# Turning token rows and router logits by transposes, and reordering the front of a fused conditioning and MoE kernel

**Profile.** One profiled execution on the slowest core, in us unless ns is written; L12 is line 12 of the kernel. 1 busy time (PEld: TensorE's weight loads), 2 busy tenths in 40 slices (PEclk: granted clock), 3 DMA queues, 4 the chain that ended last, 5 costly groups with the idle time before them and its releaser, 6 DMA issues.

```text
span 146.7 us, 2793 instructions
## 1 busy us (share of the span) xinstructions
PE 135.4 (92%) x808; PEld 113.7 (78%) x808; DVE 102.3 (70%) x269; ACT 69.9 (48%) x160; POOL 66.6 (45%) x80
## 2 busy tenths in 40 slices
PE   5997999989898979999799999999999999999870
PEld 3337687868587768999699999999999978888650
DVE  1301669998849997876789888977577653158892
ACT  4003737999536454346344455468443432017910
POOL 0600000000787787767646775776577677100000
PEclk9999999999999999999999999999999999999998
DMA  2823999988945566778776564454442222399924
GB/s 32 295 57 85 236 240 285 354 280 268 364 160 147 179 178 188 207 214 266 244 237 206 172 253 185 174 218 179 174 153 108 107 88 95 89 380 419 391 79 143
DMA packets 23741, 29.81 MB, mean 203 GB/s; under 512 B 4112, under 2 KB 20496, under 8 KB 23600
## 3 DMA queue, kind: packets, MB, share of 16 engines
q1 hardware_dynamic: 19632, 19.86, 41.0%
q0 software_dynamic: 3120, 8.52, 17.9%
q10 hardware_dynamic: 976, 1.26, 2.6%
HBM read 17.58 MB, written 6.42 MB: 164 GB/s over the span
## 4 chain that ended last, share of the span: by engine, by line
PE 58%; DVE 16%; DMA 12%; issue 5%; POOL 4%; DVEq 1%; SPq 1%; ACT 0%; ACTq 0%; POOLq 0%
PE up_ps L1011 15%; PE down_ps L1027 10%; PE down_ps L926 9%; PE gate_ps L913 5%; PE gate_ps L964 5%; POOL store_t L451 4%; PE up_ps L913 4%; DMA raw<-in_L_ffn_we 3%; PE down_ps L989 2%; DMA store_t<-y_of,token_i 2%; DMA itok_rows<-in_itok_B 2%; DMA g<-in_L_cond_weights,cond_idx 2%; DVE raw L803 2%; PE gate_ps L848 1%; DMA store_t<-cond_of 1%
## 5 line engine op out<-in xcount | busy, mean ns | idle before, releaser
L451 POOL DMA_INDIRECT store_t<-y_of,token_i x32 | 32.1, 1004 | 41.3 <-DVE token_i L714 28.6
L458 POOL DMA_INDIRECT result<-store_t,back_i x32 | 31.3, 978 | 12.9 <-DVE store_t L796 7.1
L796 DVE SCALAR_TENSOR_TENSOR store_t<-down_ps,valid,store_t 128x256 f32 x47 | 21.5, 458 | 9.3 <-DVE store_t L796 5.6
L1027 PE MATMUL down_ps<-w,gt 128*128 x94 | 24.4, 381 | 0.0
L1011 PE MATMUL up_ps<-w_hi,x_hi 128*128 x78 | 23.6, 303 | 0.9 <-DVE x_lo L762 0.9
L1011 PE MATMUL up_ps<-w_lo,x_hi 128*128 x78 | 21.9, 281 | 0.0
L1011 PE MATMUL up_ps<-w_hi,x_lo 128*128 x78 | 21.9, 281 | 0.0
L555 ACT ACTIVATE gt<-down_ps 128x256 f32<-128x256 f32 (+1 forms) x24 | 9.1, 380 | 21.5 <-PE down_ps L989 21.5
L1027 PEld LDWEIGHTS down_ps<-w,gt 128*128 128x128 f32 x94 | 16.2, 190 | 1.9 <-issue 0.5
L563 ACT ACTIVATE sil<-up_ps 128x256 f32<-128x256 f32 (+1 forms) x24 | 9.1, 379 | 15.7 <-PE up_ps L1011 12.2
L1011 PEld LDWEIGHTS up_ps<-w_hi,x_hi 128*128 128x128 f32 x78 | 14.8, 189 | 1.1 <-issue 1.1
(11 more groups left out here) (161 smaller groups left out, 237.6 us busy)
## 6 DMA issues: line engine op xcount, KB each, us to landing
xt<-store_t SPq DMA_DIRECT2D x43, 128.0 KB
raw<-in_L_ffn_we SPq DMA_DIRECT2D x30, 128.0 KB, 3.5
w<-in_L_ffn_we SPq DMA_DIRECT2D x4, 512.0 KB, 6.8
w_lo<-result SPq DMA_DIRECT2D x4, 512.0 KB, 6.4
raw<-result SPq DMA_DIRECT2D x4, 512.0 KB, 6.5
acc<-in_x SPq DMA_DIRECT2D x2, 512.0 KB, 4.7
y_of<-store_t ACTq DMA_DIRECT2D x1, 1024.0 KB, 6.1
out<-acc SPq DMA_DIRECT2D x3, 256.0 KB, 2.1
```

The costliest lines, as they stand in the source:

```text
L451: pool.indirect_dma_start(xs[:, j, :], None, y_of, bass.IndirectOffsetOnAxis(ap=token_i[:, j:j + 1], axis=0),).then_inc(tile_in[j % TT], 16)
L458: pool.indirect_dma_start(result, bass.IndirectOffsetOnAxis(ap=back_i[:, j:j + 1], axis=0), merged[:, j, :], None,).then_inc(result_out[j ...
L796: dve.scalar_tensor_tensor(out=into, in0=out_ps[n % 2][:, h, :], scalar=valid[:, it:it + 1], in1=into, op0=ALU.mult, op1=ALU.add).then_inc ...
L1027: last = pe.matmul(out_ps[b][:, h, :], gt[:, b, h, :], w2_of(experts[2 + h]), start=True, stop=True)
```

**Timings so far.**

| what | us |
|---|---|
| median of three runs | 148.55 (147.72 to 149.01) |
| the profiled execution's own time | 148.46 |
| its span in the profile | 146.7 |
| PE (TensorE matmul) busy | 135.4 |
| DVE (VectorE) busy | 102.3 |
| ACT (ScalarE) busy | 69.9 |
| POOL (GpSimd) busy | 66.6 |
| gathers of token rows (L451), 32 | 32.1 busy, 41.3 idle before them |
| granted TensorE clock, mean share | 0.997 |

**Reference program.**

```python
def cond(x, conditions, weights):            # x (32, 32, 256), weights (200, 32, 32)
    w = weights[conditions]
    return jnp.einsum('bct,bcd->bdt', x, w)

def ffn(x, w_router, we1, we3, we2, ws1, ws3, ws2):   # T = 1024 tokens, D = 256, E = 16, H = 128, HS = 512
    xt = x.reshape(T, D)
    probs = jax.nn.softmax(xt @ w_router, axis=-1)
    top_w, top_i = jax.lax.top_k(probs, 4)
    top_w = top_w / jnp.sum(top_w, axis=-1, keepdims=True)
    cw = jnp.zeros((T, E)).at[jnp.arange(T)[:, None], top_i].add(top_w)
    g = jax.nn.silu(jnp.einsum('td,edh->teh', xt, we1)) * jnp.einsum('td,edh->teh', xt, we3)
    moe_out = jnp.einsum('teh,ehd->td', g * cw[:, :, None], we2)
    shared = jax.nn.silu(xt @ ws1) * (xt @ ws3) @ ws2
    return shared / 5 + moe_out * 4 / 5

out = x + ffn(cond(x, itok, cond_weights), ...)
```

**Modification.** Router logits are turned with plain transposes, and a reduction on VectorE adds their two parts into lg in SBUF. Token rows, made before by a second product of x with the conditioning blocks, are now transposes of y_full, an fp32 copy of y that ScalarE takes from the PSUM banks. The product fold is gone. On TensorE the first shared gate stands ahead of the ranks, and halves of two down products ahead of the item table; VectorE takes gated(2) ahead of item_rows. SyncE issues the first unit's load right behind the conditioning's store, and the last three of the experts' second matrices behind the copies of pair 5.

```diff
--- before.py
+++ after.py
@@ -65,6 +65,7 @@
     HI_BEHIND = {-1: [10], 0: [11, 12], 1: [13], 2: [14], 7: [16], 9: [17], 12: [18], 14: [19]}
 
     ZEROED = 4
+    SECOND_BEHIND = 5
     FREED = [T // P - 1, 2 * T // P]
 
     PAIR_TILES = [2, 4]
@@ -144,12 +145,13 @@
             return xs[:, first:first + tiles, :].rearrange("p t d -> p (t d)")
 
         y_row = xs[:, 0:TT, :]
+        y_full = store_t[:, 0:TT, :].rearrange("p t d -> p (t d)").rearrange("p (k n) -> p k n", k=KD)
         cond_bd = early(8, 4).rearrange("p (t c) -> p t c", c=P)
         row_hot = early(16, 8).bitcast(BF16).rearrange("p (n r) -> p n r", r=P)
         tile_hot = early(24, 2).bitcast(BF16).rearrange("p (n j) -> p n j", j=TILES)
         dest_hot = early(26, 6).bitcast(BF16).rearrange("p (n m j) -> p n m j", m=3, j=TILES)
         small = early(13, 3)
-        fold = small[0:2 * E, 0:E]
+        lg = small[:, 0:TT * E].rearrange("p (t e) -> p t e", e=E)
         top_v = small[:, 128:128 + 8 * TT].rearrange("p (t k) -> p t k", k=8)
         top_i = small[:, 192:192 + 8 * TT].bitcast(U32).rearrange("p (t k) -> p t k", k=8)
         slot_te = small[:, 256:256 + TT * E].rearrange("p (t e) -> p t e", e=E)
@@ -192,11 +194,11 @@
                    for h in range(2)]
         y_ps = [[gate_ps[h], up_ps[h]] for h in range(2)]
         lgt_ps = [down_ps[1][h][0:2 * E, :] for h in range(2)]
-        lg_ps = [b[:, 0:TH * E].rearrange("p (t e) -> p t e", e=E) for b in (gate_ps[0], up_ps[0])]
+        lg_ps = [b[:, 0:TH * 2 * E].rearrange("p (t c) -> p t c", c=2 * E) for b in down_ps[0]]
         rank_ps = down_ps[1][1]
         dest_ps = down_ps[1][1][:, 0:3 * TILES].rearrange("p (m j) -> p m j", m=3)
         item_ps = down_ps[1][1][:, 3 * TILES:3 * TILES + 4 * ITEMS_UP].rearrange("p (m n) -> p m n", m=4)
-        row_ps = [down_ps[0][0], down_ps[0][1], gate_ps[1], up_ps[1]]
+        row_ps = [down_ps[1][0], gate_ps[1], up_ps[1], down_ps[0][0]]
 
         xt_ps, gu_ps, out_ps = ([b[:, :].rearrange("p (i d) -> p i d", i=2) for b in banks] for banks in (gate_ps, up_ps, down_ps[1]))
         gt_ps = [b[:, 0:2 * P].rearrange("p (i d) -> p i d", i=2) for b in down_ps[0]]
@@ -224,6 +226,7 @@
         lgt_done = sem("lgt_done")
         lgt_out = sem("lgt_out")
         lg_done = sem("lg_done")
+        y_full_done = sem("y_full_done")
         row_done = sem("row_done")
         row_out = sem("row_out")
         y_kept = sem("y_kept")
@@ -242,6 +245,7 @@
         items_done = sem("items_done")
         w_in = [sem(f"w_in{n}") for n in range(E + NSH)]
         w_2_in = sem("w_2_in")
+        w_2_last = sem("w_2_last")
         w_2_late = sem("w_2_late")
         weighted = sem("weighted")
         act_hi = sem("act_hi")
@@ -352,21 +356,23 @@
 
             sp.wait_ge(gathered, 16)
             sp.dma_start(cond_of.rearrange("b (a n) -> (b a) n", a=4), cond_g).then_inc(cond_kept, 16)
+            load(0)
 
             sp.wait_ge(cond_kept, 16)
             sp.wait_ge(zeroed, 1)
             for q in range(Q // 2):
                 block_in(sp, q)
             sp.wait_ge(cond_in, 16 * Q)
-            load(0)
             load(1)
             sp.dma_start(w_2[:, E:E + FRONT, :], ws2[0:FRONT * H].rearrange("(s h) d -> h s d", h=H)).then_inc(w_2_in, 16)
             load(UNITS - LATE)
             for n in range(2, UNITS - LATE):
                 load(n)
-            for q in range(4):
-                e = slice(q * E // 4, (q + 1) * E // 4)
-                sp.dma_start(w_2[:, e, :], we2[e].rearrange("e h d -> h e d")).then_inc(w_2_in, 16)
+            def load_second(e):
+                return sp.dma_start(w_2[:, e, :], we2[e].rearrange("e h d -> h e d"))
+
+            for e in (slice(0, 4), slice(4, 8), slice(8, E - LATE)):
+                load_second(e).then_inc(w_2_in, 16)
             registers = {}
 
             def copy_pair(n):
@@ -392,6 +398,8 @@
                 copy_pair(n)
                 if n in LOAD_BEHIND:
                     load(LOAD_BEHIND[n])
+                if n == SECOND_BEHIND:
+                    load_second(slice(E - LATE, E)).then_inc(w_2_last, 16)
             sp.wait_ge(dve_lo, turn[FRONT + 4] + 1)
             sp.dma_start(raw[:, 4, :].rearrange("p (s d) -> p s d", d=D), ws2[FRONT * H:NSH * H].rearrange("(s h) d -> h s d", h=H)).then_inc(w_2_late, 16)
 
@@ -435,8 +443,6 @@
                                pattern=[[-1, P]], channel_multiplier=1).then_inc(const_done, 1)
             pool.affine_select(out=tri[:, :], in_=tri[:, :], compare_op=ALU.is_gt, fill=0.0, base=0,
                                pattern=[[1, P]], channel_multiplier=-1).then_inc(const_done, 1)
-            pool.wait_ge(const_done, 9)
-            pool.tensor_tensor(fold[:, :], ident[0:2 * E, 0:E], ident[0:2 * E, E:2 * E], ALU.add).then_inc(const_done, 1)
 
             pool.wait_ge(y_kept, 16)
             pool.wait_ge(token_done, 1)
@@ -489,18 +495,22 @@
                 for k in range(KD):
                     act.wait_ge(cond_done, KD * h + k + 1)
                     act.activation(y_hi[:, k, h * HALF:(h + 1) * HALF], y_ps[h][k][:, :], ACT.Copy).then_inc(y_hi_done, 1)
+            high(0)
             for h in range(2):
                 act.wait_ge(lgt_done, h + 1)
                 act.activation(lgt[:, h, :], lgt_ps[h], ACT.Copy).then_inc(lgt_out, 1)
-                high(h)
+            for h in range(2):
+                for k in range(KD):
+                    act.wait_ge(y_lo_done, KD * h + k + 1)
+                    act.activation(y_full[:, k, h * HALF:(h + 1) * HALF], y_ps[h][k][:, :], ACT.Copy).then_inc(y_full_done, 1)
+            high(1)
             for j in range(4):
                 if j == 1:
                     act.wait_ge(diff_done, 1)
                     act.activation(top_e[:, :, :], top_d[:, :, :], ACT.Exp).then_inc(exp_done, 1)
                 act.wait_ge(row_done, j + 1)
 
-                act.activation(y_row[:, 2 * j:2 * j + 2, :].rearrange("p i (k c) -> p i k c", k=KD),
-                               row_ps[j][:, :].rearrange("p (i c k) -> p i k c", i=2, k=KD), ACT.Copy).then_inc(row_out, 1)
+                act.activation(y_row[:, 2 * j:2 * j + 2, :], row_ps[j][:, :].rearrange("p (i d) -> p i d", i=2), ACT.Copy).then_inc(row_out, 1)
             act.wait_ge(row_out, 4)
             act.dma_start(y_of.rearrange("(p t) d -> p t d", t=TT), y_row).then_inc(y_kept, 16)
 
@@ -637,12 +647,14 @@
 
             for h in range(2):
                 dve.wait_ge(lg_done, h + 1)
-                for t in range(TH):
-                    step(dve.max(top_v[:, TH * h + t, :], lg_ps[h][:, t, :]))
+                r = slice(TH * h, TH * h + TH)
+                chain(dve.tensor_reduce(lg[:, r, :], lg_ps[h].rearrange("p t (m e) -> p t e m", e=E), AX.X, ALU.add))
+                for t in range(TH * h, TH * h + TH):
+                    step(dve.max(top_v[:, t, :], lg[:, t, :]))
             dve.wait_ge(route, done[0])
             dve.tensor_tensor(top_d[:, :, :], top_v[:, :, 0:TOP_K], top_v[:, :, 0:1].to_broadcast((P, TT, TOP_K)), ALU.subtract).then_inc(diff_done, 1)
             for t in range(TT):
-                step(dve.max_index(top_i[:, t, :], top_v[:, t, :], lg_ps[t // TH][:, t % TH, :]))
+                step(dve.max_index(top_i[:, t, :], top_v[:, t, :], lg[:, t, :]))
             dve.wait_ge(route, done[0])
             chain(dve.tensor_tensor(pick[:, :, :, :], count_i[:, 0:E].bitcast(U32).rearrange("p (a b e) -> p a b e", a=1, b=1).to_broadcast((P, TT, TOP_K, E)),
                                     top_i[:, :, 0:TOP_K].rearrange("p t (k a) -> p t k a", a=1).to_broadcast((P, TT, TOP_K, E)), ALU.is_equal))
@@ -717,8 +729,8 @@
             dve.scalar_tensor_tensor(out=back_i[:, :], in0=token_i[:, :], scalar=float(TOP_K), in1=dest_ps[:, 2, :],
                                      op0=ALU.mult, op1=ALU.add).then_inc(back_done, 1)
             item_bounds()
+            gated(2)
             item_rows()
-            gated(2)
             dve.wait_ge(items_out, 1)
             dve.wait_ge(zeroed, 2)
             pair_e = item_ps[0:1, 0, :].rearrange("p (n i) -> p n i", i=2)
@@ -859,24 +871,23 @@
                                          start=(k == 0 and m == 0), stop=(k == KD - 1 and m == 1))
                 last.then_inc(lgt_done, 1)
 
-            def token_row(t):
-                j, i = t // 2, t % 2
-                last = pe.matmul(row_ps[j][:, i * D:(i + 1) * D], cond_bd[:, t, :], acc[:, t, :], start=True, stop=True)
-                if i == 1:
-                    last.then_inc(row_done, 1)
+            def token_rows(j):
+                pe.wait_ge(y_full_done, max(2 * (j // 2) + 2, (0, 3, 4, 0)[j]))
+                for i in range(2):
+                    for k in range(KD):
+                        t = 2 * j + i
+                        last = pe.transpose(row_ps[j][:, i * D + k * P:i * D + (k + 1) * P], y_full[:, k, t * P:(t + 1) * P], ident[:, :])
+                last.then_inc(row_done, 1)
 
             def turn_logits(h):
```

(32 more changed lines are left out.)

**Effect.** New time over old: 0.9894, so faster.

The changed kernel took 146.95 us (median of four runs, 146.37 to 147.24) against 148.62 for the kernel before: a ratio of 0.9894 with a 95% interval of 0.9845 to 0.9943. Timed again beside the first three experiments it took 147.72 against 148.78 (medians of 12 and 29 runs), a ratio of 0.9937 (0.9898 to 0.9977). A few runs of most kernels fall in a slower state; the medians include them and the ratios leave them out, so kernels are best compared by their ratios. The gain is 1.67 us by the first comparison; by the second it is 1.06 by the medians and 0.9 by the ratio. The profiled execution took 146.95 us with a span of 145.2, 1.5 less than before.

What follows compares the result with a forecast made beforehand. TensorE sets the end (135.4 us of work in a 146.7 span), so gains lie in an earlier pair-pipeline start; 148.5 - 1.1 = 147.4, rounded down to 147.3 us for earlier loads, range 146.2 to 148.4.

Steps and rivals of the forecast that it cites:

- 1.0 us on the routing chain: Logits to mask: 1.4 us gained up to the maxima, less the added reduction; net 1.0 us on mask, token_i and gathers.
- The reduction was to stand on the path once: VectorE, before each half's maxima: the added reduction costs an estimated 0.3 us, on the path once, with 0.1 us of latency.
- taking the row product out from between the halves: TensorE, between the two halves' turning of the logits: the new order saves the row product's 0.63 us.
- The mask's gain reaches token_i whole, because the steps behind are VectorE's: Mask to token_i: the steps are a chain of VectorE, so the mask's 1.0 us also reaches token_i and the gathers.
- The early load does no harm in the likely case: SyncE's queue, behind the conditioning's store: the early load takes its issue out of the way of the others.
- its way to slower: Early load delays the conditioning's blocks by a microsecond, late matrices hold tile copies at pair 6: 149.8 us; slower, chance 0.07.
- the other loads' earlier issue: Load queue: loads start earlier, so the sum of 147.4 us is rounded down to 147.3.
- Filling TensorE's wait ahead of the item table: TensorE: two down halves ahead of the item table; a 0.5 us wait filled, down(1) and gated(3) end about 1.2 us earlier.
- The shared gate ahead of the ranks: TensorE: shared gate moves ahead of the ranks, named with the down halves' move as filling a 0.5 us wait.
- Three late matrices are small: Load queue: the three late matrices are small beside the later queue; no time was given for them.
- The gain carries to the end: Pair pipeline: from about 47 us TensorE has only two waits of 0.9 us, so an earlier start is what can win.

Runs made afterwards that it cites:

- the first three experiments: Changed kernel with first load back behind the blocks' wait, first load behind the block reads, or second matrices all at the front: ratios 0.9919, 0.9896, 0.9928.

**Why the prediction was right, and where its terms were off.**

The forecast was 147.3 us, 1.2 below the kernel before; the change measured 146.95, and 147.72 when timed again, which is 1.67 and 1.06 us below by the medians, 0.9 by the second ratio (0.9937). Outcome and size were right, the size in part by luck: the early load cost 0.4 us that the sum had at nothing, and the new order of TensorE's and VectorE's work ahead of the item table gave 0.5 us for which the sum had 0.1 at most (1.0 us of its 1.1 are the routing chain). The main cause is the one that was named first: the router logits are turned by transposes, four in 0.38 us, instead of fp32 products, four in 0.99. As the only edit to the kernel before, the transposes took 0.87 us off the stretch from the first conditioning product to token_i, the row numbers that the gathers wait for (22.59 us instead of 23.46; the whole change had 22.39), and the kernel took 147.63 us, a ratio of 0.9893 (0.9842 to 0.9943). With the products put back alone the stretch took 0.52 us more than in the change, and the kernel 148.66 us, a ratio of 0.9993 (0.9956 to 1.003). The "TensorE: Matmul & The Clock Gate" page of the Trainium skill, section "Terms", says that the transpose mode makes fp32 four times faster; the trace agrees in kind, with a factor of 2.6 for these four small ones.

- **1.0 us on the routing chain.** The forecast took it as 0.55 us of the second half's turning, 0.9 us by an earlier start of it, less 0.4 for the added reduction. From the first conditioning product to the mask it was 1.23 us (11.46 to 10.23) and to token_i 1.07 (23.46 to 22.39). The sum was nearly right, but two of its reasons were not. The reduction was to stand on the path once; both do, 0.30 us each, while the second half's turning is off the path (it starts 6.55 us after the first product instead of 7.49, 0.9 earlier as forecast, while VectorE is still at the first half). And taking the row product out from between the halves was to give 0.63 us. With that product still in its place, the transposes alone gave 0.87 of the 1.07 us, because the second half waited for ScalarE's copy of the logits (0.33 us) and not for the product. What the last 0.20 us come from, no run separates.
- **The mask's gain reaches token_i whole, because the steps behind are VectorE's.** That step failed, if by little. 0.16 us were lost between them (mask to token_i took 12.00 us before and 12.16 after). Between them ScalarE had become the path, with the last rows' copy, three splits of weights in a high and a low part, a table load of 1.28 us, silu and the one-hot copies up to 33.85 us, and VectorE waited 0.55 us for its second silu. With the transposes alone, where ScalarE issued the y store at 22.90 us and not at 24.48, it took 12.02 us and the step held. In the change, one split moved behind that silu gave 0.12 us back.
- **The early load does no harm in the likely case.** This is the first shared unit's load, issued right behind the conditioning's store. That it does no harm was wrong: it cost 0.4 us of the 1.07 at once. The forecast had the mechanism, at 1 us, only as its way to slower. In eight profiles with the load in front of the block reads the first product started 4.71 to 5.00 us behind the start of the conditioning's store; in the three with the load behind the wait for the blocks, 4.22 to 4.29; in the three with the load right behind the reads, 4.24, 4.28 and once 4.70. The "DMA: Bandwidth & Descriptors" page of the Trainium skill, section "Queues, rings and completion order", says that on each DMA engine descriptors are consumed in ring order; the trace fits that, as the last read behind the load landed after 2.40 us instead of 2.10, but doesn't prove it, as a read landed after 2.52 us once with no load in front. Nor did the other loads' earlier issue, for which the sum was rounded down by 0.1 us, bring anything that shows: with the first load put back the kernel took 147.61 us beside 147.72 (ratios of 0.9919 and 0.9937).
- **Filling TensorE's wait ahead of the item table.** The forecast had the down products end about 1.2 us earlier, in step with the gathers, which were to come 1.0 us earlier. token_i came 0.67 us earlier, the gated product of step 3 1.17 (43.06 instead of 44.23) and the turn of pair 1 (the pairs of expert tiles count from 0) 1.16. With the old order put back alone, pair 1 came 0.48 us later behind token_i (11.41 instead of 10.93). So the 1.2 us were right, but nearly half of them came from this order and not from the gathers' lead.
- **The shared gate ahead of the ranks** was named as part of that filling. It is worth nothing up to token_i: put back behind the ranks, it took TensorE's idle time ahead of the first down product from 1.57 to 0.17 us, and token_i came just as long after the first product (22.39 us).
- **Token rows by transposes** had no term of their own in the sum. In the new order the ranks do need them: with rows by the product in the same place they started at 23.43 us with the mask ready at 22.9, token_i came 0.94 us later, and the kernel took 148.28 us (0.9976, 0.9933 to 1.0018). But with the rows left as they were, product and place, the logits' transposes alone lost only 0.20 us against the whole change: the transposed rows pay for the new order and won little by themselves.
- **Three late matrices are small.** Right: with the last experts' second matrices loaded at the front again, and not behind pair 5's copies, the kernel took 147.22 us, a ratio of 0.9928 beside 0.9937.
- **The gain carries to the end.** Right as a rule, loose in size. From pair 10 on every profile but one takes 71.95 to 72.3 us. Between token_i and pair 10, TensorE still waits for two things that come from memory: the copies of the tiles for pairs 2 and 3 (0.2 to 2.8 us in these profiles) and the low part of unit 16's weights, unit 16 being the expert that opens the second group (0 to 1.4 us). In the first profile of the change they added up to 1.35 us, where the kernel before had 1.8, and so the span gained 1.5 us where pair 1 had gained 1.16. As that stretch took 38.45 and 38.07 us in the change's two profiles and the kernel before was profiled once, how much of the last 0.4 us is luck isn't known. With unit 16's load issued one pair earlier the second wait was gone and that stretch took 37.7 us, against 38.1 and 38.5 in the change; the time's interval (0.9836 to 0.9946) doesn't tell it from the change.

What stays open is what makes the copies land early or late: one edited kernel that had token_i 0.4 us earlier than the change then waited 2.8 us for pair 3's tile, and no run varied that transfer alone. The size of the gain, between 0.9 and 1.7 us, is not settled by the timed runs either, nor is it shown in time that the whole change beats the logits' transposes alone.

**What to carry to other kernels.**

Turn small fp32 tiles by transposes and let another engine do the sum that the product did on the side, when that engine waits anyway (VectorE had waited 1.19 us for the second half's products here). Count each removed piece against what its successor waits for next; here the next wait was another engine's copy, and the removed row product gave nothing of its own. Look twice at anything issued on a queue between a store and the reads that wait for it, even in an idle slot of the issuing engine: here it cost 0.4 us; and a load that is tied to a late stage of a pipeline for convenience (unit 16's) can be the wait that closes a stage. Try the parts of a change one by one on the kernel before as well as undoing them: here one part alone had token_i at 34.38 us, and all of them together at 34.70.

**What the runs showed of the hardware that was not expected.**

- A transfer's landing depends on more than what is queued in front of it. With the first load behind the block reads the last of these landed after 2.06 and 2.10 us in two profiles and after 2.52 in a third.
- The stretch from token_i to pair 10, fed by gathers, copies and one load, took 37.7 to 40.3 us over 14 profiles, while the stretch before it repeated to 0.04 us where its code was the same. A change of 0.5 us ahead of such a stretch shows in the marks of one trace and not in the median of a dozen runs.
